# A fused attention and expert block: fourteen of a pair's twenty probability blocks through device memory instead of eight, with the loads and the order of the steps changed

### What does this kernel compute?

```python
h = _layernorm(x, axis=-1) * (1 + ca) + sa
x = x + ga * _L0_attn_ref(h, ...)      # 16 heads of 64
h = _layernorm(x, axis=-1) * (1 + cb) + sb
x = x + gb * _L0_ffn_ref(h, ...)       # 4 rounds, 4 experts, the best 2 by gate

# _L0_attn_ref
q = jnp.einsum('bpm,hmd->bphd', x, Q_w) + Q_b          # k and v alike
logits = jnp.einsum('bqhd,bkhd->bhqk', q, k) / math.sqrt(D_HEAD)
logits = jnp.where(causal, NEG_MASK, logits)
scores = jax.nn.softmax(logits, axis=-1)
attn = jnp.einsum('bhqk,bkhd->bqhd', scores, v)
return jnp.einsum('bqhd,hdm->bqm', attn, O_w) + O_b
```

### What was edited?

Fourteen blocks of a pair (keys 0 to 255) now take the way through memory, and six stay with TensorE. VectorE turns the fourteen in two parts of two tiles each, the first as soon as GpSimd has normalised those two tiles; `blocks` and `pt0` grow from 1024 to 1792 columns and each transfer from 512 KB to 896 KB a pair. VectorE copies one half bank instead of two banks. The loads of the expert weights, which stood ahead of the first block transfer, are now issued between the transfers of the first four pairs. The orders of the parts change, and the transposes of a row's gated attention stand ahead of the pair's own.

```diff
--- before.py
+++ after.py
@@ -38,10 +38,11 @@
 
     PT_OFF = [0, 512, 896, 1152]
-    PT_COLS = 768
-
-    TURNED = [(h, i, j) for h in range(2) for i, j in ((1, 1), (2, 1), (3, 1), (2, 2), (3, 2), (3, 3))]
-    BLOCKS = 2 * TILES * P
+    PT_COLS = 384
+
+    TURNED = [(h, i, j) for h in range(2) for i, j in ((2, 2), (3, 2), (3, 3))]
+    MOVED = 7
+    BLOCKS = 2 * MOVED * P
 
 
@@ -60,12 +61,13 @@
 
     ORDER = {
-        "pe": [("scores", 1), ("scores", 2), ("scores", 0), ("scores", 3), ("turn", 0), ("turn", 1), ("turn", 2),
-               ("items", 0), ("project", 0), ("rows", 1), ("items", 1), ("values", 0), ("rows", 0)],
-        "act": [("scores", 1), ("scores", 2), ("scores", 0), ("turn", 0), ("items", 0), ("scores", 3), ("items", 1),
-                ("values", 0), ("rows", 0)],
-        "dve": [("rows", 0), ("scores", 1), ("scores", 2), ("scores", 0), ("scores", 3), ("blocks", 0), ("rows", 1),
-                ("inverse", 0), ("items", 0), ("turn", 1), ("turn", 2), ("inverse", 1), ("rows", 2), ("rows", 3)],
+        "pe": [("scores", 1), ("scores", 2), ("scores", 0), ("scores", 3), ("turn", 0), ("turn", 1), ("items", 0),
+               ("items", 1), ("rows", 1), ("project", 0), ("rows", 0), ("values", 0)],
+        "act": [("scores", 1), ("scores", 2), ("scores", 0), ("turn", 0), ("scores", 3), ("items", 0), ("rows", 0),
+                ("items", 1), ("values", 0)],
+        "dve": [("rows", 0), ("scores", 1), ("scores", 2), ("scores", 0), ("scores", 3), ("blocks", 0), ("rows", 4),
+                ("blocks", 1), ("rows", 1), ("inverse", 0), ("inverse", 1), ("turn", 1), ("rows", 2), ("items", 0),
+                ("rows", 3)],
         "pool": [("rows", 0), ("split", 0), ("inverse", 0), ("inverse", 1), ("rows", 1)],
     }
 
@@ -262,11 +264,7 @@
         def pt_place(s, g):
 
             base = 2 * s % 4 * PT_COLS
-            if g == 0:
-                return pt[:, base:base + 512]
-            if g == 1:
-                return pt[:, base + 512:base + 1024]
-            return pt[:, base + 1024:base + 1536]
+            return pt[:, base:base + 512] if g == 0 else pt[:, base + 512:base + 768]
 
         def tile_count(b, pair, i, h):
 
@@ -389,17 +387,23 @@
             sp.dma_start(raw["wo"].rearrange("p (n m) -> p n m", m=D),
                          ow_d.rearrange("(n two) d m -> (two d) n m", two=2)).then_inc(ld_w["wo"], 16)
             sp.dma_start(xs[:, TILES:, :], xv[:, TILES:, :]).then_inc(ld_x[1], 16)
-            sp.dma_start(w1_raw[:, :].rearrange("p (e f) -> p e f", e=E), w1_d.rearrange("e h f -> h e f")).then_inc(ld_ffn, 16)
-            sp.dma_start(w2_raw[:, :].rearrange("p (e c h) -> p e c h", e=E, c=FC),
-                         w2_d.rearrange("e (c p) h -> p e c h", p=P)).then_inc(ld_ffn, 16)
-            sp.dma_start(wg_sb[:, :].rearrange("p (r e) -> p r e", r=R), wg_d.rearrange("r h e -> h r e")).then_inc(ld_ffn, 16)
-            for t in range(TILES):
-                sp.dma_start(bg_sb[:, :, t, :], bg_d.partition_broadcast(P)).then_inc(ld_ffn, 16)
-
+
+            def load_experts(s):
+
+                if s == 0:
+                    sp.dma_start(w1_raw[:, :].rearrange("p (e f) -> p e f", e=E), w1_d.rearrange("e h f -> h e f")).then_inc(ld_ffn, 16)
+                if s == 1:
+                    sp.dma_start(w2_raw[:, :].rearrange("p (e c h) -> p e c h", e=E, c=FC),
+                                 w2_d.rearrange("e (c p) h -> p e c h", p=P)).then_inc(ld_ffn, 16)
+                if s == 2:
+                    sp.dma_start(wg_sb[:, :].rearrange("p (r e) -> p r e", r=R), wg_d.rearrange("r h e -> h r e")).then_inc(ld_ffn, 16)
+                if s == 3:
+                    for t in range(TILES):
+                        sp.dma_start(bg_sb[:, :, t, :], bg_d.partition_broadcast(P)).then_inc(ld_ffn, 16)
 
             def blocks_step(b, s):
 
-                sp.wait_ge(dve_blocks, b * PAIRS + s + 1)
+                sp.wait_ge(dve_blocks, (b * PAIRS + s) * 2 + 2)
                 sp.sem_inc(sp_waited, 1)
                 after(sp, blocks_in, (b * PAIRS + s - 1) * 64)
                 sp.dma_start(blocks_dram[s % 2], blocks[:, :]).then_inc(blocks_out, 16)
@@ -412,6 +416,7 @@
 
             for s in range(PAIRS):
                 blocks_step(0, s)
+                load_experts(s)
             with sp.Fori(1, B) as b:
                 for s in range(PAIRS):
                     blocks_step(b, s)
@@ -497,7 +502,7 @@
                     after(pe, act_item["q"], nth("q", pair, row))
                     after(pe, dve_item["k"], nth("k", pair, row))
                     if there(b):
-                        after(pe, dve_pt, (b * PAIRS + s) * 2)
+                        after(pe, dve_pt, b * PAIRS + s)
                 if i == 3:
                     late = [index + rel * 2 * TILES for kind, index, rel in ITEMS[s - 1] if kind == "v"]
                     if late:
@@ -515,9 +520,10 @@
 
             def weights_of(pair, h, j):
 
-                if j == 0:
-                    return pt0[:, pair % 2, :, :].rearrange("p i (h t x) -> p h t i x", h=2, t=TILES)[:, h, :, :, :]
-                start = (2 * pair + h) % 4 * PT_COLS + PT_OFF[j] - S
+                if j < 2:
+                    blocks_of = pt0[:, pair % 2, :, :].rearrange("p i (h t x) -> p h t i x", h=2, t=MOVED)[:, h]
+                    return blocks_of[:, 0:4] if j == 0 else blocks_of[:, 4:7]
+                start = (2 * pair + h) % 4 * PT_COLS + PT_OFF[j] - PT_OFF[2]
                 return pt[:, start:start + S - j * P]
 
             def values(b, s):
@@ -529,7 +535,7 @@
                 else:
                     after(pe, act_att, row * PAIRS + pair)
                     after(pe, act_pt, row * PAIRS + pair + 1)
-                after(pe, dve_pt, (row * PAIRS + pair) * 2 + 2)
+                after(pe, dve_pt, row * PAIRS + pair + 1)
                 after(pe, blocks_in, (row * PAIRS + pair) * 64 + 64)
                 for j in range(TILES):
                     for h in range(2):
@@ -584,9 +590,9 @@
                     if part == "scores" and there(scored(b, s)[0]):
                         scores(b, s, i)
                     if part == "turn" and there(b):
+                        if s == 2 and i == 0 and there(b - 1):
+                            turn_gated(b - 1)
                         turn(b, s, i)
-                        if s == 2 and i == 2 and there(b - 1):
-                            turn_gated(b - 1)
                     if part == "values" and there(weighted(b, s)[0]):
                         values(b, s)
                     if part == "items":
@@ -762,7 +768,7 @@
                                      bias=biasT[:, VB + pair:VB + pair + 1]).then_inc(act_att, 1)
 
             def turned(b, s):
-                after(act, pe_t, (b * PAIRS + s) * 3 + 1)
+                after(act, pe_t, (b * PAIRS + s) * 2 + 1)
                 nc.scalar.copy(pt_place(s, 0), ps[4][:, :]).then_inc(act_pt, 1)
 
             def step(b, s):
@@ -895,22 +901,24 @@
                                                    -SCALE, BIG, ALU.add, ALU.min, negmax[:, h, i:i + 1]).then_inc(dve_min, 1)
 
             def turned(b, s, g):
-                after(dve, pe_t, (b * PAIRS + s) * 3 + g + 1)
+                after(dve, pe_t, (b * PAIRS + s) * 2 + g + 1)
                 dve.sem_inc(dve_waited, 1)
-                bank = ps[4 + g][:, :]
+                bank = ps[4 + g][:, 0:256]
                 nc.vector.tensor_copy(pt_place(s, g), bank).then_inc(dve_pt, 1)
 
-            def turn_blocks(b, s):
-
-                after(dve, pool_prob, (b * PAIRS + s) * 2 + 2)
-                after(dve, blocks_out, (b * PAIRS + s) * 16)
+            def turn_blocks(b, s, n):
+
+                after(dve, pool_prob, (b * PAIRS + s) * 2 + n + 1)
+                if n == 0:
+                    after(dve, blocks_out, (b * PAIRS + s) * 16)
                 dve.sem_inc(dve_waited, 1)
-                pair = prob[:, 2 * s % 4:2 * s % 4 + 2, :]
-                turned_to = blocks[:, :].rearrange("p (j h t x) -> p h t j x", j=4, h=2, t=TILES)
-                nc.vector.transpose(turned_to[:, :, 0:2, :, :], pair[:, :, 0:2 * P].rearrange("p h (t j x) -> p h t j x", t=2, j=4))
-                nc.vector.transpose(turned_to[:, :, 2:4, :, :], pair[:, :, P_OFF[2]:P_OFF[2] + 6 * P]
-                                    .rearrange("p h (t j x) -> p h t j x", t=2, x=32)[:, :, :, 0:4, :]
-                                    ).then_inc(dve_blocks, 1)
+                turned_to = blocks[:, :].rearrange("p (j h t x) -> p h t j x", j=4, h=2, t=MOVED)
+                for i in TILE_ORDER[2 * n:2 * n + 2]:
+                    keys = min(2, i + 1)
+                    last = nc.vector.transpose(turned_to[:, :, i:i + 3 * keys - 2:3, :, :],
+                                               prob[:, 2 * s % 4:2 * s % 4 + 2, P_OFF[i]:P_OFF[i] + keys * P]
+                                               .rearrange("p h (t j x) -> p h t j x", t=keys, j=4))
```

(5 more changed lines are left out.)

### Where does the old version spend its time?

One profiled execution on the slowest core, in us unless ns is written; L12 is line 12 of the kernel. 1 busy time (PEld: TensorE's weight loads), 2 busy tenths in 40 slices (PEclk: granted clock), 3 DMA queues, 4 the chain that ended last, 5 costly groups with the idle time before them and its releaser, 6 DMA issues.

```text
span 1369.8 us, 26980 instructions
## 1 busy us (share of the span) xinstructions
PE 1319.5 (96%) x6874; PEld 981.6 (72%) x6874; DVE 1039.8 (76%) x2938; ACT 1029.9 (75%) x2374; POOL 652.6 (48%) x891
## 2 busy tenths in 40 slices
PE   6699999999999999996999999999999999999998
PEld 4366666666666666654788888788887888888887
DVE  6578878787878888775777777777677777777776
ACT  5477776777777777774788888778887888888886
POOL 5376766667677667665233333232323333333332
PEclk9899999999999999998999999999999999999999
DMA  7333333333333333331101011101121111211011
GB/s 197 94 124 109 109 124 108 122 109 118 113 108 120 111 109 121 123 109 47 62 32 62 32 65 45 63 31 61 41 67 36 59 53 40 70 39 63 31 62 47
DMA packets 84029, 110.80 MB, mean 81 GB/s; under 512 B 18853, under 2 KB 57306, under 8 KB 83930
## 3 DMA queue, kind: packets, MB, share of 16 engines
q1 hardware_dynamic: 83786, 109.41, 24.7%
q10 hardware_dynamic: 144, 0.39, 0.1%
HBM read 73.86 MB, written 35.91 MB: 80 GB/s over the span
## 4 chain that ended last, share of the span: by engine, by line
PE 84%; DVE 7%; issue 4%; DMA 2%; POOL 1%; ACT 1%; SPq 1%; DVEq 0%; POOLq 0%; ACTq 0%
PE bank L538 10%; PE bank L513 9%; PE bank L641 8%; PE bank L643 8%; PE bank L658 8%; PE bank L642 8%; PE bank L657 8%; PE bank L656 8%; PE bank L554 5%; PE bank L457 4%; PE bank L459 4%; PE bank L458 4%; DMA prob_blocks<-blocks 1%; DVE neg_s L894 1%; DVE norm L937 1%
## 5 line engine op out<-in xcount | busy, mean ns | idle before, releaser
L1093 DVE TENSOR_TENSOR hid_lo<-bank,hid_hi 128x512 fp32r<-128x512 f32 x512 | 344.6, 689 | 162.2 <-ACT hid_hi L816 158.1
L811 ACT ACTIVATE bank<-bank,biasT 128x512 f32<-128x512 f32 x512 | 342.2, 669 | 111.9 <-PE bank L643 109.0
L1319 POOL TENSOR_TENSOR cur<-cur,share 128x512 f32<-128x512 f32 x127 | 164.3, 1294 | 488.4 <-DVE share L1101 477.8
L1255 POOL TENSOR_SCALAR prob<-prob,rinv 128x256 f32<-128x256 f32 (+3 forms) x512 | 262.3, 536 | 184.8 <-DVE rinv L919 184.8
L755 ACT ACTIVATE prob<-neg_s,negmax 128x256 f32<-128x256 f32 (+3 forms) x512 | 281.5, 552 | 42.3 <-DVE negmax L894 41.9
L894 DVE CUSTOM_DVE_ANT_0 neg_s<-bank,mask 128x256 f32<-128x256 f32 (+3 forms) x512 | 220.1, 487 | 102.7 <-PE bank L513 97.7
L816 ACT CAST hid_hi<-bank 128x512 fp32r<-128x512 f32 x512 | 295.2, 614 | 0.0
L641 PE MATMUL bank<-cur_hi,w_hi 128*128 128x512 f32 x512 | 202.8, 396 | 5.3 <-DVE hid_lo L1093 4.7
L643 PE MATMUL bank<-cur_hi,w_lo 128*128 128x512 f32 x512 | 201.1, 393 | 0.0
L642 PE MATMUL bank<-cur_lo,w_hi 128*128 128x512 f32 x512 | 201.0, 393 | 0.0
L658 PE MATMUL bank<-hid_hi,w_lo 128*128 128x512 f32 x508 | 197.8, 389 | 0.0
(11 more groups left out here) (151 smaller groups left out, 1982.4 us busy)
## 6 DMA issues: line engine op xcount, KB each, us to landing
prob_blocks<-blocks SPq DMA_DIRECT2D x64, 512.0 KB, 2.6
pt<-prob_blocks SPq DMA_DIRECT2D x256, 128.0 KB, 3.0
cwb<-expert_weights SPq DMA_DIRECT2D x128, 256.0 KB, 3.7
expert_weights<-cwT SPq DMA_DIRECT2D x128, 2.0 KB
out_x<-x_sb SPq DMA_DIRECT2D x7, 256.0 KB, 2.3
w_raw<-in_L_ffn_W SPq DMA_DIRECT2D x1, 1024.0 KB, 12.7
prob<-in_L_attn_Q_w SPq DMA_DIRECT2D x1, 512.0 KB, 5.8
prob<-in_L_attn_K_w SPq DMA_DIRECT2D x1, 512.0 KB, 7.4
```

The costliest lines, as they stand in the source:

```text
L811: nc.scalar.activation(ps[c][:, :], ps[c][:, :], ACT.Gelu_apprx_tanh, bias=biasT[:, b1:b1 + 1]).then_inc(act_hid, 1)
L1093: nc.vector.tensor_tensor(hid_lo[n % 2][:, c, :], ps[c][:, :], hid_hi[n % 2][:, c, :].bitcast(F32), ALU.subtract).then_inc(dve_lo, 1)
```

### What were the times without the change?

| | before |
|---|---|
| time, median of 3 | 1372.62 us (1369.84 to 1372.73) |
| the profiled execution | 1371.8 us, span 1369.8 us |
| busy over the span: TensorE, VectorE, ScalarE, GpSimd | 96%, 76%, 75%, 48% |
| busy in 360 to 410 us (50 us, attention): the same four | 49.85, 40.60, 37.30, 34.49 us |
| DMA share and rate in that stretch | 0.33, 108 GB/s |
| granted TensorE clock in that stretch | 1.00 |

### What was expected?

The prediction took TensorE to set the pace in the attention. From 1372.6 us it took 49 (transposes) and 8 (opening), and added 8 (waits for VectorE) and 4 (late blocks): 1327.6 us, predicted 1327 us, range 1309 to 1353 us.

### What happened to the run time?

Change in run time: +4.5%.

The changed kernel takes 1434.28 us (median, 1430.1 to 1435.95) against 1371.65 us: a ratio of 1.0453, 95% interval 1.0441 to 1.0466. It is slower by 63 us where 45 us less were forecast.

What follows compares the result with a forecast made beforehand.

Steps and rivals of the forecast that it cites:

- TensorE sets the pace, and six transposes fewer give 0.77 us a pair, 49 us: Attention: TensorE, busy 49.85 of 50 us, loses six of twelve transposes a pair, 0.77 us, so 49 us over 64 pairs.
- Of some 4 us to spare nearly all goes, for 4 us of lost time in all: Blocks through memory: last read lands near 362 us, product wants it at 366.0; late blocks cost 4 us in the sum.
- The strongest way to slower: Attention: blocks 1.5 us late at every pair plus VectorE's peaks, pair 9.4 us, about 1378 us; chance of slower 0.08.
- The transfers get longer by 1 us each or more: Way through memory: the write and the read of a pair's blocks each take an estimated 1 us longer or more.
- VectorE's added work is +0.1 us a pair and fits, but for 1 us in each row: VectorE: longer turning, shorter copies, +0.1 us on about 7.5 us a pair; TensorE waits 1 us a row, 8 us.
- The opening gains 8 us: Opening: first product with v waits 12.5 us for blocks queued behind expert weights; moving those loads later saves 8 us.

### Why was the prediction wrong?

The kernel became 63 us slower where 45 us less were forecast. The main cause of the 63 us is the time that a pair's blocks need from VectorE's turning over memory to the product with v. It grew beyond what the steps leave, above all by the transfers of 896 KB instead of 512 KB: with only the transfers cut back to 512 KB, so that the product leaves out part of the probabilities, the changed kernel took 1371 us (one time) instead of 1434 us, no more than the kernel before. That the saving of TensorE's work doesn't show even then has a second cause, waits for VectorE and GpSimd.

- **TensorE sets the pace, and six transposes fewer give 0.77 us a pair, 49 us.** The first half was true of the kernel before (49.85 of 50 us busy), and the saving was real though somewhat smaller: twelve transposes took 1.53 us a pair, six 0.87 us, so 0.66 us, 42 us in all. The step that failed is the one from saved work to saved time. TensorE's idle time grew from 4 to 45 us of 400 us. With each of the six done twice the changed kernel took 1428.9 us, not more than the 1434.3 us without: TensorE's work no longer set the step.

- **Of some 4 us to spare nearly all goes, for 4 us of lost time in all.** This is the step that turned the sign. The spare time between the landing of a pair's blocks and their product was read from one step, and it was the most generous: 3.6 us there, 1.4 us in the very next, 2.7 us in the mean of 39 pairs and 1.2 us at the least. Against that stood +0.85 us of turning, +1.05 us from write to reads (2.77 to 3.82 us) and a read that lands 4.2 us after its issue instead of 3.0 us, 3.1 us together, besides a TensorE that comes to the product sooner. The kernel before with nothing but 896 KB transfers already took 1401 us against 1372 us. The prediction also priced a shortfall once; it recurs at every pair, since a late product delays the scores behind it and these the turning of the pair after the next. In the changed kernel 55 pairs took 36 us more than before.

- **The strongest way to slower: 1.5 us late at every pair, a pair of 9.4 us, about 1378 us.** The mechanism was the right one, but slower was given a chance of only 0.08, and the price was too low: a pair took 9.87 us. (9.4 us a pair is 11 us more over 64 pairs; with the opening's 8 us off that gives 1375 or 1376 us.) The waits cost twice, once as waits and once by the clock: after 2.7 us without work the product ran at a granted clock of 0.55 and took 3.78 us instead of 2.37 us. Over the whole run the product was busy for 170.2 us instead of 154.7 us.

- **The transfers get longer by 1 us each or more.** Right in size: the write's landing went from 2.6 to 3.6 us, the read's from 3.0 to 4.2 us.

- **VectorE's added work is +0.1 us a pair and fits, but for 1 us in each row.** Its sum was about right: 2.23 us for the turning against 1.38 (2.41 forecast), 0.40 us for one copy against 1.28 for two. (VectorE's 7.6 us of a new pair's 8.46 us are a share of 0.90, not 0.91.) The wait for VectorE's normalised tokens came as foreseen, 8.1 us in five rows, 1.6 us each. What the step missed is where the other work stands. The turning got longer by 0.85 us ahead of the write and ahead of the reciprocals that release GpSimd's normalising, while the copies that got shorter come behind. With eight blocks turned instead of fourteen, the changed kernel took 1404 instead of 1434 us at long transfers, and 1355 instead of 1371 us at short ones. And even with both cut, 1355 us and 8.92 us a pair, TensorE's 0.66 us showed by less than half (0.30 us): its work fell by 0.51 us a pair and its idle time rose by 0.21 us, nearly all of it waits for VectorE's minima and normalised tokens (7.4 and 4.9 us of 400 us). How much of that the new order of the parts brings was not measured alone.

- **The opening gains 8 us.** It lost 13 us. The first product's wait of 12.5 us did not go away, it moved to the fifth pair and became 16.1 us. It came less from the large weights (in the changed kernel the write behind the first of them was followed by its reads after 8.1 us) than from the loads that spread small tables over all partitions: the write behind those was followed by its reads after 16.2 us before and after 18.5 us now. With the loads back ahead of the first write the kernel took 1424 us, 10 us less, but the opening still took 95.9 us, against 99.0 us and, before, 85.6 us. With the loads left where the change put them and transfers of 512 KB it took 86.7 us. So most of the opening's loss is the long transfers' as well.

What stays open: whether a transfer of 896 KB is longer only by its own bytes or also because one pair's write and another's reads share the DMA engines. A pure delay of about 1.9 us (one tiny copy, waited for) at 512 KB took the kernel from 1371 to 1399 us, so time alone does a part; the long transfers add more than that to the way, and how much of their cost is that time alone was not separated further.

### What carries over to other kernels?

Work taken off the busiest engine and sent through memory is paid in time on the way, and in this kernel that began to count once it was longer than the shorter gaps between landing and use: read that gap over all steps of a period, not in one, and compare it with the added turning, write, wait and read together. If the consumer is in a loop with the producer, a lack recurs each time round, and here it brought the granted clock down as well, to 0.55 behind one wait. Work saved on the busiest engine is time saved only as far as the next limit lets it: here, with the transfers short again, none of 49 us showed. One run that only lengthens the transfers, with no other change, prices that part of the idea before it is built.

### What did the runs show of the hardware beyond what was expected?

- Four loads of 8 KB that spread small tables over the partitions took 14.6 us (median) to land, more than a load of 1024 KB of weights (8.0 us), and a write of 896 KB issued 5 us after them was followed by its reads only after 18.5 us.
- A copy of 512 bytes in memory landed 1.8 us after its issue, a write of 512 KB after 2.6 us and one of 896 KB after 3.6 us.
- TensorE's granted clock was 0.91 in 2.8 us with almost no work, 0.55 in the 3.2 us behind them in which it worked again, and 1.00 in the 10 us after that.
